# Even reads of a recurrent block: nine identity products on PE in place of a reduction on VectorE

**Profile.** How to read it: one execution, slowest core, us unless ns; L and a number is a source line. 1 busy time by engine, 2 the same in 40 slices (tenths; PEclk the granted TensorE clock), 3 DMA queues, 4 the chain that set the end, 5 groups by cost and what they waited for, 6 DMA issues and landing times.

```text
span 555.2 us, 5983 instructions
## 1 busy us (share of the span) xinstructions
PE 378.2 (68%) x1321; PEld 227.6 (41%) x1321; DVE 453.1 (82%) x1746; ACT 232.3 (42%) x427; POOL 361.2 (65%) x284
## 2 busy tenths in 40 slices
PE   0779559555974784687838796787748563783845
PEld 0334144243432532453534544563434252363634
DVE  3603998985899999878996899878978899999942
ACT  2545554763245622743345532742354224233411
POOL 2250166589759964699449974799439949933931
PEclk9999769978875898678965996688966755665655
DMA  5176517408241806066242906083333810301143
GB/s 159 38 117 127 93 27 152 77 2 172 36 82 39 166 33 115 0 120 138 32 81 52 181 24 113 5 140 95 52 62 69 169 20 1 95 1 20 38 94 77
DMA packets 205016, 43.24 MB, mean 78 GB/s; under 512 B 188274, under 2 KB 202674, under 8 KB 204980
## 3 DMA queue, kind: packets, MB, share of 16 engines
q1 hardware_dynamic: 202964, 41.94, 39.3%
q10 hardware_dynamic: 2016, 0.92, 0.6%
HBM read 23.45 MB, written 19.40 MB: 77 GB/s over the span
## 4 chain that ended last, share of the span: by engine, by line
DVE 23%; PE 22%; POOL 20%; ACT 9%; DMA 9%; issue 6%; SPq 0%; POOLq 0%; ACTq 0%; DVEq 0%
POOL PQ L537 10%; PE PJ L1476 9%; DMA z_scratch<-Z 5%; DMA LB<-z_scratch 3%; PE PJ L1488 3%; PE GATE_B L1514 3%; DVE MP L1250 3%; DVE S L1272 2%; DVE R L1158 2%; DVE D_B L1255 2%; DVE D_B L1262 2%; POOL Z L612 2%; PE UP_B L1541 2%; POOL HID L502 2%; POOL HID L504 2%
## 5 line engine op out<-in xcount | busy, mean ns | idle before, releaser
L1476 PE MATMUL PJ<-XC,w_tap 128*128 128x512 f32 x192 | 93.6, 634 | 17.0 <-ACT YA L799 15.8
L537 POOL TENSOR_TENSOR PQ<-S,Q 128x2048 f32<-128x2048 f32 (+4 forms) x25 | 73.5, 2971 | 3.5 <-DVE S L1280 3.4
L1476 PEld LDWEIGHTS PJ<-XC,w_tap 128*128 128x128 f32 x192 | 38.2, 202 | 66.5 <-issue 41.1
L1272 DVE SCALAR_TENSOR_TENSOR S<-S,GA,D_B 128x64 f32<-128x64 f32 x256 | 59.1, 272 | 0.0
L496 POOL TENSOR_TENSOR HID<-HID,h_s 128x1408 f32<-128x1408 f32 x8 | 20.7, 2589 | 58.3 <-DVE h_s L1098 58.3
L1213 DVE TENSOR_TENSOR VP<-LB,D_B 128x48 f32<-128x48 f32 x256 | 57.5, 225 | 0.0
L1250 DVE TENSOR_TENSOR MP<-S,K_B 128x256 f32<-128x256 f32 x128 | 53.5, 418 | 4.1
L1262 DVE TENSOR_TENSOR D_B<-K_B,DT 128x256 f32<-128x256 f32 x128 | 53.9, 421 | 1.0
L1514 PE MATMUL GATE_B<-SQ,ident 128*128 128x128 f32 x128 | 26.7, 393 | 40.9 <-ACT SQ L837 40.9
L502 POOL TENSOR_TENSOR HID<-HM,HID 128x1408 f32<-128x1408 f32 x8 | 25.3, 3162 | 44.2 <-ACT HM L749 44.2
L1255 DVE TENSOR_REDUCE D_B<-MP 128x32 f32<-128x256 f32 x128 | 53.4, 417 | 0.0
(11 more groups left out here) (200 smaller groups left out, 924.1 us busy)
## 6 DMA issues: line engine op xcount, KB each, us to landing
z_scratch<-Z SPq DMA_DIRECT2D x8, 768.0 KB, 7.2
LB<-z_scratch SPq DMA_DIRECT2D x8, 768.0 KB, 5.4
z_scratch<-Z SPq DMA_DIRECT2D x8, 512.0 KB, 5.7
LB<-z_scratch SPq DMA_DIRECT2D x8, 512.0 KB, 4.8
OC<-reads_scratch SPq DMA_DIRECT2D x16, 256.0 KB, 3.3
z_scratch<-Z SPq DMA_DIRECT2D x8, 256.0 KB, 5.2
LB<-z_scratch SPq DMA_DIRECT2D x8, 256.0 KB, 4.9
reads_scratch<-VH SPq DMA_DIRECT2D x8, 256.0 KB, 2.5
```

The costliest lines, as they stand in the source:

```text
L537: g.tensor_tensor(PQ[x][:, m0:m1, :, 0:HD].rearrange("q m (h j) i -> q (m h) j i", j=HD), S[:, slot:slot + n].rearrange("q m h j i -> q (m ...
L1272: ins = v.scalar_tensor_tensor(S[:, new, hl].rearrange("q j i -> q (j i)"), S[:, slot, hl].rearrange("q j i -> q (j i)"), GA[p][:, hl, m:m ...
L1476: ins = mm(o, w_tap[:, u - 3, j, :], XC[:, :, j:j + CT], start=(j == 0), stop=(j == TAPS - 1))
```

**Old kernel.**

- median of three runs: 559.42 us
- profiled execution: 557.0 us, span 555.2 us
- mean granted TensorE clock: 0.774
- VectorE (DVE) busy: 453.1 us, 82%
- PE busy (matmuls): 378.2 us, 68%
- GpSimd (POOL) busy: 361.2 us, 65%
- ScalarE (ACT) busy: 232.3 us, 42%
- `R<-PQ` reductions on VectorE, 18: 38.9 us

**Computes.**

```python
def step(carry, x):
    vec, St = carry
    ...
    pred = jnp.einsum('bhij,bhi->bhj', St, kt)
    delta = vt - pred
    S_new = at[..., None, None] * St + bt[..., None, None] * (kt[..., :, None] * delta[..., None, :])
    read = jnp.einsum('bhij,bhi->bhj', S_new, qt)
    return ((vec_new, S_new), (vec_new, read))
...
m = _rmsnorm(reads, rms_m_w).reshape(b, s, D)
vread = _rmsnorm(vec_states, rms_v_w)
gate = jax.nn.sigmoid(og_in)
return (jnp.concatenate([m, vread], axis=-1) @ W_out + b_out) * gate
```

**Change tried.** The even products of chunk c-1 are no longer reduced by VectorE. PE adds their nine terms by nine products with the identity, 256 columns each, into a part of the bank `T_B`, queued behind the value projection of chunk c+2 (in the last body behind `down` of chunk c-1), and ScalarE copies the sum into `R`. The copy stands in ScalarE's queue ahead of `vec_square` of chunk c-2 in the middle bodies, and the vector products also wait for it, since they write the same bank. The count of finished reductions is split into one for odd (`rd_red`) and one for even reads (`even_red`). The last chunk's own reads, which come after the loop, are still reduced on VectorE.

```diff
+        RE = T_B[:, 64:64 + NM * LO]
...
+            def copy_even(ch):
+                c = num(ch)
+                act.wait_ge(s["even_sum"], c + 1)
+                if past(6 * c):
+                    act.wait_ge(s["reads"], 6 * c)
+                a.activation(R[:, 0].rearrange("q m l -> q (m l)"), RE, ACT.Copy).then_inc(s["even_red"], 1)
+
             def reads_square(ch):
                 c = num(ch)
-                act.wait_ge(s["rd_red"], 2 * c + 2)
+                act.wait_ge(s["rd_red"], c + 1)
+                act.wait_ge(s["even_red"], c + 1)
...
                         evac_qkv(nxt2, 2)
+                    copy_even(prv)
                     if has(c, -2):
                         vec_square(prv2)
...
                     silu_down(prv)
+                    copy_even(prv)
                     vec_sqrt(prv2)
...
-                if m == 6:
-                    reads_reduce(prv, 0)
-                elif m == 8:
+                if m == 8:
...
-                elif m == 7:
-                    reads_reduce(prv, 0)
...
+            def sum_even(ch):
+
+                c = num(ch)
+                pe.wait_ge(s["reads"], 6 * c + 4)
+                pe.wait_ge(s["ht"], NG * c + NG)
+                if c > 1:
+                    pe.wait_ge(s["vsd"], c - 1)
+                products = PQ[0].rearrange("q m l i -> q (m l) i")
+                for i in range(HD + 1):
+                    ins = mm(RE, ident[:, :], products[:, :, i], start=(i == 0), stop=(i == HD))
+                ins.then_inc(s["even_sum"], 1)
...
                 pe.wait_ge(s["rms_sd"], c + 1)
+                pe.wait_ge(s["even_red"], min(c + 2, NC))
...
                         project(nxt2, *TURNS[4])
+                    sum_even(prv)
                     if has(c, -2):
                         final_vec(prv2)
...
                         down(prv, t)
+                    sum_even(prv)
                     final_vec(prv2)
```

More of the change, by code:

```diff
@@ L157, in build @@
                  "rc_done sq_ready ss_ready st_ready ri_ready prepb cq_ready reads_early rotated prod pred delta outer decay state gs "
-                 "vprod vec vec_out kb vr_set reads rd_red rsq rms_sum rms_sd rms_inv vsq fin_m fin_v vsd vinv v2 sm outsum out_ready "
+                 "vprod vec vec_out kb vr_set reads rd_red even_sum even_red rsq rms_sum rms_sd rms_inv vsq fin_m fin_v vsd vinv v2 sm outsum out_ready "
                  "qxd xoff qxp hoff xq_tr xqt gu sg hmul qhd qhp ht_tr ht dn gl gg og gt lastsum last_ready").split()
@@ L551, in reads_odd @@
                 pool.wait_ge(s["state"], NM * c + NM)
-                if past(2 * c):
-                    pool.wait_ge(s["rd_red"], 2 * c)
+                if past(c):
+                    pool.wait_ge(s["rd_red"], c)
                 reads_times(ch, 1, 0, NM, NM * p + 1)
@@ L558, in reads_even @@
                 c, p = num(ch), ch[1]
+                if past(c):
+                    pool.wait_ge(s["even_red"], c)
                 reads_times(ch, 0, 0, 1, state_slot(p, 0))
@@ L566, in early_odd @@
                 pool.wait_ge(s["state"], NM * c + EARLY)
-                pool.wait_ge(s["rd_red"], 2 * c - 1)
+                pool.wait_ge(s["rd_red"], c)
                 reads_times(ch, 1, 0, EARLY, NM * p + 1, s["reads_early"])
@@ L1160, in reads_reduce @@
                 if m1 == NM:
-                    ins.then_inc(s["rd_red"], 1)
+                    ins.then_inc(s["rd_red" if x else "even_red"], 1)
             def reads_inv(ch):
```

**Estimate beforehand.** The prediction took the middle chunks to be bound by a loop of waits through PE, ScalarE, the Q/K store and GpSimd's reads, without VectorE. Sum: 559.4 + 16 - 5 = 570 us, 80% range 563 to 577.

**Outcome.** Change in run time: +7.7%.

The kernel takes 608.0 us with the change (median of four runs: 599.85, 606.5, 609.49 and 609.67) against 559.29 us before in the same series. Two of the four, 609.49 and 609.67 us, count as slow runs, over 1.5% above the fastest, so the ratio, 1.077 times the time before with a 95% interval of 1.065 to 1.089, is taken from the two others, whose mean is 603.2 us. The forecast was 570 us.

What follows compares the result with a forecast made beforehand.

Steps and rivals of the forecast that it cites:

- The direction, and the loop: Middle chunks: a loop without VectorE bounds them, so a sum on PE delays the store; slower by over 0.5%: 0.87.
- nine products of two passes 3.9 us: Price of one even sum on PE: 216 ns per 256-column pass, 3.9 us in all, or 4.1 us by short identity passes.
- The term of +16 us for four loops: Four middle chunks that store a next chunk and finish an old one: square, products and store start about 4 us later.
- The first body, counted as zero: First body that stores a next chunk and finishes an old one: no vector products there, so no added time.
- forecast as 5 us shorter: Near the end the chain runs through VectorE; two reductions on it are taken away: -5 us.
- the sum itself should mostly fit: Near the end PE and ScalarE wait, so the sum should mostly fit there, even at the lower clock.
- The rival: Store has slack, the four delays are swallowed, the end's two reductions remain as gain: 554 us; faster by over 0.5%: 0.07.

**Why the prediction was wrong.**

The main cause of the measured loss is that the sum takes twice the time it was priced at, in a place where every microsecond of it delays the next chunk: PE reads the nine terms with a spacing of 36 bytes and needs 458 ns for a pass of 256 columns, of which each product takes two, so 8.24 us for a sum. With the same passes reading contiguous blocks, and nothing else changed, the sum took 3.90 us and the kernel 575.5 us, where the change took 603.2 us (mean of its runs of 599.9 and 606.5 us).

- **The direction, and the loop, were right.** The forecast said that in the middle chunks VectorE is not on the path, and that a sum on PE delays the vector products, behind them the Q/K store, and so the next chunk. The changed kernel's chain of waits shows just that: the sum, the copy, the square, the vector products, PE's sums of the squares and the issue of the store, each starting within 0.1 us of the end of the one before. Moving the contiguous sum behind the vector products took the kernel from 575.5 to 563.1 us.

- **The step that failed: "nine products of two passes 3.9 us".** The price was taken from passes of 512 columns that read them in contiguous runs (431 ns, so 216 for half as many) and from short identity passes (228 ns). Those short passes also read spaced elements, every 32 bytes, but only 64 of them: at the spaced pace, 458 ns for 256 columns, they would take an estimated 115 ns, half of what such a pass took, so a slow read need not show in their price. What the sum costs in the kernel's own form was 8.24 us, so the delay per loop was 8 us and not 4. The term of +16 us for four loops came out at +37.5 us. With the contiguous read it came out at +17.4 us, near the forecast. Of the 37.5 us, 34.9 had built up by the start of the vector products, which came 147.7 us after the reads over the four bodies, against 112.8 before. About 31 us of that are the four sums; the other 4.2 lie in the first projections behind the reads, one of which ran 6.65 us at a granted clock of 0.55 where it had run 3.70 us at 1.00. In the kernel that only shortened the wait at the end, where all four of these projections ran in 3.7 us, the four bodies took 278.9 us, 30.9 more than before the change.

- **A page that bears on this.** The Trainium skill, page "SBUF — State Buffer", section "Door 1: The DMA port swizzle", states that SBUF has 16-byte lines and that each access which crosses to a new line pays a penalty, so that four fp32 elements is as far as one strides for free. The trace agrees for the spacing tried, 36 bytes, where no two columns share a line: 458 ns against 217. No run here read 256 columns at a spacing between 4 and 36 bytes, so where the cost sets in isn't shown.

- **The first body, counted as zero, cost 3.5 us.** There the sum goes through ScalarE's queue: copy, square, mean squares, and behind them the next squares and the rounding of the feed-forward block. With contiguous reads this stretch took 54.7 us, against 55.2 before: zero was right for a sum of 4 us and wrong for one of 8.

- **The end was forecast as 5 us shorter and became 8.2 us longer.** Two reductions did leave the path. But "the sum itself should mostly fit" failed: sums of 8.2 us stood on the chain in both last bodies. And a wait was overlooked: the vector products of chunk 6 were made to wait for the eighth even sum, the last chunk's reduction on VectorE, and so ran behind it, ahead of the last mean squares. With that wait alone shortened, the stretch from the last reduction to the end fell from 25.8 to 19.6 us. With contiguous reads, the sum moved and this wait shortened, the last two bodies and the end took 121.2 us, 5.5 us less than before the change. That is the size of the forecast gain, but not shown to be its cause: sums of 5.9 and 3.9 us still stood on the chain of that kernel, and the granted clock of the stretch was 0.69 where it had been 0.60.

- **The rival**, slack in the store that swallows the delays, did not occur: the vector products came 34.9 us later in the four bodies, and the bodies became 37.5 us longer.

With contiguous reads, the moved sum and the shorter wait together the kernel took 555.7 us, 0.992 times the kernel before. It sums other terms than the reference asks for. Laying out the products with the term outermost would make the read contiguous for the right terms, but then GpSimd writes with a spacing; that was not tried. About 4 us of the four loops remained over the kernel before in it (252.1 against 248.0 us): 2.0 lie ahead of the vector products, where the first projections took 1.7 us more, and 2.1 behind them; the cause of the latter stays open.

**What to carry to other kernels.**

Before work is moved to PE as sums by the identity, look at how the moving operand lies in memory: here a spacing of nine fp32 elements made each pass of 256 columns 2.1 times as long, and a price from contiguous passes, or from short spaced ones, did not show it. Then look for the place: with the same contiguous sum the middle bodies were about 1 us longer than before the change when it stood behind the products that release the next store, and over 4 us longer when it stood ahead of them. When a counter is split or a new wait goes into a helper that several chunks share, follow its number for the last chunks too; here one `min(c + 2, NC)` put products behind the last reduction and cost 6 to 7.5 us.

**What the runs showed of the hardware.**

- A pass of 256 fp32 columns took 217 ns when it read contiguous columns and 458 ns at a spacing of 36 bytes, while VectorE worked in both stretches (3.83 of 3.90 us, 8.07 of 8.24 us).
- The spaced sum kept its length when the granted clock was lower: 8.24 us at 1.00 and 8.22 us at 0.88 (of which the first 2.0 us at 0.50), where the contiguous sum went from 3.90 us at 1.00 to 5.50 us at 0.74.
